# Copy and scaling moved ahead within a tile, two buffers in the drain, and another order of the first loads

## The edit

In the first stage x is loaded ahead of all weights; q and k weights have a semaphore of their own, and the waits for all eight loads become waits for the group that is used. The second halves of packed k and q are issued after the first half of q has landed. In the layers ScalarE copies `oU` ahead of the hT copies, and VectorE scales k ahead of the third value. In the last two rounds the w2 products go to `X` banks and not to `F[1]`, the parts of every second tile go to the space of `kT`, both gated products are VectorE's, and ScalarE loads the log-and-exp table no more.

```diff
@@ -99,6 +99,7 @@
     B = [bank("B0"), bank("B1")]
 
     s_w = sem("weights_loaded")
+    s_wqk = sem("qk_weights_loaded")
     s_w0 = sem("next_weights_loaded")
     s_x = sem("x_loaded")
     s_xr = [sem(f"x_rows_loaded{i}") for i in range(2)]
@@ -224,13 +225,15 @@
                 sp.dma_start(qk8[par][which][16 * t:16 * t + 16, :, ot], parts[which][:, part, ot]
                              ).then_inc(s_pack[par][which], 16)
 
-        for dst, name in ((wq, "Wq"), (wk, "Wk"), (wv, "Wv"), (wo, "Wo")):
+        load_x(0)
+        for dst, name in ((wq, "Wq"), (wk, "Wk")):
+            sp.dma_start(dst[:], w[name].rearrange("(k p) o -> p k o", p=P)).then_inc(s_wqk, 16)
+        sp.dma_start(bq[:], w["bq"]).then_inc(s_wqk, 16)
+        sp.dma_start(bk[:], w["bk"]).then_inc(s_wqk, 16)
+        for dst, name in ((wv, "Wv"), (wo, "Wo")):
             sp.dma_start(dst[:], w[name].rearrange("(k p) o -> p k o", p=P)).then_inc(s_w, 16)
-        sp.dma_start(bq[:], w["bq"]).then_inc(s_w, 16)
-        sp.dma_start(bk[:], w["bk"]).then_inc(s_w, 16)
         sp.dma_start(b_row[:, OUT], w["bo"].unsqueeze(0)).then_inc(s_w, 16)
         sp.dma_start(b_row[:, VALUE], w["bv"].unsqueeze(0)).then_inc(s_w, 16)
-        load_x(0)
         sp.wait_ge(s_bo, 5)
         for t in range(3):
             sp.dma_start(b_rows[t:t + 1], b_terms[0:1, t]).then_inc(s_bor, 16)
@@ -241,6 +244,7 @@
         sp.wait_ge(s_part, part_count(0, 2, 2))
         first_pack(sp, 1, slice(0, 1), FIRST, s_first)
         sp.wait_ge(s_part, part_count(0, 3, 2))
+        sp.wait_ge(s_first[0], PACKED_FIRST[0])
         first_pack(sp, 1, slice(0, CT), REST, s_rest)
         first_pack(sp, 0, slice(0, CT), REST, s_rest)
         if W0 is not None:
@@ -356,8 +360,8 @@
             nc.scalar.activation(ZI, ln_z[:], ACT.Exp, scale=-1.0).then_inc(s_zp, 1)
 
         nc.scalar.preload_act_table_set("natural_log_exp_and_others")
-        act.wait_ge(s_w, 16 * 8)
         evacuate_xT(0)
+        act.wait_ge(s_wqk, 16 * 4)
         for i, part in ORDER:
             part_of_qk(0, i, part)
         act.wait_ge(s_part, part_count(0, 3, 2))
@@ -411,7 +415,7 @@
 
     @block.vector
     def _(dve):
-        dve.wait_ge(s_w, 16 * 8)
+        dve.wait_ge(s_w, 16 * 4)
         rest = [b_row[0:1], b_rest[0:1, 0], b_rest[0:1, 1]]
         for t in range(3):
             if t:
@@ -608,9 +612,9 @@
             if pair == 1:
                 last.then_inc(s_z, 1)
 
-        pe.wait_ge(s_w, 16 * 8)
         pe.wait_ge(s_x, 16)
         transpose_x(0)
+        pe.wait_ge(s_wqk, 16 * 4)
         for i in range(4):
             for k in range(CT):
                 project_qk(0, i, k)
@@ -618,6 +622,7 @@
                 less_part(0, i, part)
         pe.wait_ge(s_pz, 1)
         pe.wait_ge(s_bor, 16 * 3)
+        pe.wait_ge(s_w, 16 * 4)
         for tile in range(TILES):
             for k in range(CT):
                 project_v(0, tile, k)
@@ -923,6 +928,19 @@
         h, t, d = ((0, 1, 2), (1, 0, 2), (1, 1, 2), (0, 0, 1))[w_]
         return h, t, d, n - d
 
+    def draining(n):
+        return n >= ALL_SEQS
+
+    def output_bank(n, w_):
+
+        return X[w_ % 2][:, 0:CH] if draining(n) else F[1][:, output_tile(n, w_)[1]]
+
+    spare_parts = [kT[:, part].rearrange("p b c q -> p (b c) q")[:, 0:CHUNKS] for part in range(2)]
+
+    def parts_of(n, t, part):
+
+        return spare_parts[part] if draining(n) and t == 1 else u_parts[:, part]
+
     def finished_half(n, w_):
 
         return (0 if w_ == 1 else 1), 2, n - 2
@@ -1064,15 +1082,19 @@
             if not seq_exists(m):
                 return
             pool.wait_ge(s_um[t], 2 * m + h + 1)
-            need(pool, s_w2, 4 * m + 2 * h + t)
-            nc.gpsimd.tensor_copy(u_parts[:, HIGH], of_gated(t, h)).then_inc(s_uh[t], 1)
+            if draining(n):
+                need(pool, s_w2, 4 * m + 2 * h + t - 1)
+                pool.wait_ge(s_S, 2 * ALL_TILES)
+            else:
+                need(pool, s_w2, 4 * m + 2 * h + t)
+            nc.gpsimd.tensor_copy(parts_of(n, t, HIGH), of_gated(t, h)).then_inc(s_uh[t], 1)
 
         def gated_low(n, w_):
             h, t, _, m = output_tile(n, w_)
             if not seq_exists(m):
                 return
             pool.wait_ge(s_uh[t], 2 * m + h + 1)
-            nc.gpsimd.tensor_tensor(u_parts[:, LOW], of_gated(t, h), u_parts[:, HIGH], ALU.subtract
+            nc.gpsimd.tensor_tensor(parts_of(n, t, LOW), of_gated(t, h), parts_of(n, t, HIGH), ALU.subtract
                                     ).then_inc(s_ul[t], 1)
 
         nc.gpsimd.memset(zero_col[:], 0.0).then_inc(s_c, 1)
@@ -1112,7 +1134,7 @@
                     rotate(T + 1)
                 if tile_exists(T + 1):
                     norms(T + 1, (w_ + 1) % 2)
-                if w_ % 2 == 1:
+                if w_ % 2 == 1 and not draining(n):
                     gated(pool, nc.gpsimd, n, w_, 1)
                 if w_ % 2 == 1:
                     h, d, m = finished_half(n, w_)
@@ -1235,11 +1257,11 @@
                     layernorm(T - 2, p, (w_ - 2) % TILES, par if w_ >= 2 else 1 - par)
                 if feed:
                     gate(T, 0, w_, layer)
-                if tile_exists(T + 1) or tile_exists(T - 2):
-                    evacuate_hT(T, w_)
                 if tile_exists(T - 1):
                     act.wait_ge(s_AV, T)
                     nc.scalar.activation(oU[:], M[:].rearrange("p (b q) -> p b q", q=P), ACT.Copy).then_inc(s_oU, 1)
+                if tile_exists(T + 1) or tile_exists(T - 2):
+                    evacuate_hT(T, w_)
                 if tile_exists(T - 2):
                     evacuate_hnT(T, n, w_, layer)
                 if live:
@@ -1260,7 +1282,7 @@
                                              ).then_inc(s_ge, 1)
                 if feed:
                     gate(T, 1, w_, layer)
-                if w_ % 2 == 0:
+                if w_ % 2 == 0 and not draining(n):
                     nc.scalar.preload_act_table_set("natural_log_exp_and_others")
                 if tile_exists(T + 1):
                     guess_norms(T + 1)
@@ -1431,14 +1453,16 @@
                     rot_products(T + 1, (w_ + 1) % TILES, layer(0 if w_ < 3 else 1))
                 if w_ % 2 == 0:
                     gated(dve, nc.vector, n, w_, 0)
+                    if draining(n):
+                        gated(dve, nc.vector, n, w_, 1)
                 if feed:
                     value(T, 1, w_, layer)
                 if live:
                     row_max(T, w_, 1)
+                if tile_exists(T + 1):
+                    scale_k(T + 1, 1 - p)
                 if feed:
                     value(T, 2, w_, layer)
-                if tile_exists(T + 1):
-                    scale_k(T + 1, 1 - p)
                 if finished(n, w_, layer):
                     final_norm(*finished(n, w_, layer))
                 if tile_exists(T - 1):
@@ -1461,7 +1485,7 @@
                     dve.wait_ge(s_w2, 4 * m + 2 * h + t + 1)
                     if t == 0 and not (isinstance(m, int) and m == 0):
                         dve.wait_ge(s_stored[h], 16 * m)
-                    nc.vector.tensor_tensor(xo[h][:, t], F[1][:, t], x2[pm][:, 2 * h + t], ALU.add).then_inc(s_xo, 1)
+                    nc.vector.tensor_tensor(xo[h][:, t], output_bank(n, w_), x2[pm][:, 2 * h + t], ALU.add).then_inc(s_xo, 1)
                 if split_at(n, w_) is not None:
                     split_low(split_at(n, w_))
 
@@ -1600,7 +1624,8 @@
                 need(pe, s_Fa, f)
             elif i == 1:
                 need(pe, s_Fa, f - 2)
-                need(pe, s_xo, T - 7)
+                if T <= ALL_TILES:
+                    need(pe, s_xo, T - 7)
             else:
                 pe.wait_ge(s_Fa, f - 1)
             size = HC if c < CHUNKS - 1 else GATE_AT + LAST
@@ -1687,13 +1712,13 @@
                     pe.wait_ge(s_ul[t], 2 * m + h + 1)
                     if (h, t) == (0, 0) and m % SEQS == 0:
                         pe.wait_ge(s_split, SPLITS.index(("w2", m // SEQS)) + 1)
-                    if feed:
+                    if draining(n):
+                        pe.wait_ge(s_xo, T - 8)
+                    else:
                         pe.wait_ge(s_Fa, 3 * (T - TILES) + 2)
-                    else:
-                        pe.wait_ge(s_xo, T - 7)
                     for c in range(CHUNKS):
                         for a, b in PART_PAIRS:
-                            last = nc.tensor.matmul(F[1][:, t], u_parts[:, a, c], w2[:, b, c],
+                            last = nc.tensor.matmul(output_bank(n, w_), parts_of(n, t, a)[:, c], w2[:, b, c],
                                                     start=(c == 0 and (a, b) == PART_PAIRS[0]),
                                                     stop=(c == CHUNKS - 1 and (a, b) == PART_PAIRS[-1]))
                     last.then_inc(s_w2, 1)
```

## What the kernel has to compute

```python
# x: 16 sequences of 512 tokens x 256 channels, fp32
x = layernorm(x + attention(x))     # 16 heads of 16; softmax over the HEADS (axis=1), then @ Wo.T + bo
y = x
for l in range(2):                  # two layers
    h = shift_token(y)              # second half of the channels comes from the token before
    q, k, v = split(h @ wqkv[l])    # 8 heads of 64
    q, k = l2norm(q) * q_scale[l], l2norm(k) * k_scale[l]
    q, k = rotary_xpos(q, k)
    y = y + local_attention(q, k, v) @ wo[l]      # window of 128, looks one window back
    h = layernorm(shift_token(y)) * ln_g[l] + ln_b[l]
    a, g = split(h @ w1[l] + b1[l])               # 682 hidden
    y = y + (a * gelu(g)) @ w2[l] + b2[l]
return layernorm(x + y)
```

## Baseline

| | before |
|---|---|
| median of three runs | 4078.71 us (4073.84 to 4080.69) |
| the profiled execution: its own time | 4080.16 us |
| its span | 4078.3 us |
| granted TensorE clock, mean | 0.988 |
| TensorE matmul busy | 3877.4 us (95%) |
| TensorE weight load busy | 3289.1 us (81%) |
| VectorE busy | 3042.1 us (75%) |
| ScalarE busy | 2907.3 us (71%) |
| GpSimd busy | 2497.7 us (61%) |

### One profiled run, no edit

The page is one execution under the profiler, slowest core; times in us unless marked ns, Lnnn a source line. Parts: engine busy times, 40 slices in busy tenths (PEclk is TensorE's granted clock), DMA queues, the critical chain, the costliest instruction groups (busy, mean ns, idle before and its releaser), DMA issues. The chain is left out here.

```text
span 4078.3 us, 97966 instructions
## 1 busy us (share of the span) xinstructions
PE 3877.4 (95%) x36832; PEld 3289.1 (81%) x36832; DVE 3042.1 (75%) x7287; ACT 2907.3 (71%) x7341; POOL 2497.7 (61%) x2360
## 2 busy tenths in 40 slices
PE   6999999999999779999999999999999999999997
PEld 4777777777777668888888888888888888888886
DVE  4888888888888766666666666666777777777775
ACT  4767767677776567777777777777777777777774
POOL 4999999999999834444444444444444444444444
PEclk9999999999999999999999999999999999999998
DMA  7453444444454001000000000010000100010000
GB/s 111 70 72 66 68 72 72 71 66 71 70 75 61 29 31 33 15 17 15 23 15 17 23 15 18 15 42 23 20 25 20 30 20 25 20 31 23 23 25 26
DMA packets 179338, 159.38 MB, mean 39 GB/s; under 512 B 22322, under 2 KB 177844, under 8 KB 178868
## 3 DMA queue, kind: packets, MB, share of 16 engines
q1 hardware_dynamic: 177716, 152.60, 20.5%
q10 hardware_dynamic: 1152, 0.52, 0.1%
HBM read 52.40 MB, written 25.17 MB: 19 GB/s over the span
## 5 line engine op out<-in xcount | busy, mean ns | idle before, releaser
L384 ACT ACTIVATE a_p<-a_S 128x512 f32<-128x512 f32 x1024 | 528.8, 603 | 217.8 <-PE a_S L574 217.8
L280 POOL TENSOR_TENSOR a_z<-a_p 128x1024 f32<-128x1024 f32 x256 | 604.9, 2363 | 100.7 <-ACT a_p L384 96.1
L1542 PE MATMUL b_X<-b_wqkv,b_hT 128*128 128x512 f32 x2304 | 650.6, 418 | 1.3 <-DVE b_hT L1367 1.3
L1611 PE MATMUL b_F<-b_hnT,b_w 128*128 128x256 f32 (+1 forms) x4224 | 587.1, 287 | 7.8 <-issue 5.8
L1611 PEld LDWEIGHTS b_F<-b_hnT,b_w 128*128 128x128 f32 (+1 forms) x4224 | 535.5, 188 | 20.5 <-issue 8.4
L1288 ACT ACTIVATE b_p<-b_S,b_nb 128x256 f32<-128x256 f32 (+1 forms) x1024 | 444.2, 446 | 144.0 <-DVE b_nb L1340 139.3
L1542 PEld LDWEIGHTS b_X<-b_wqkv,b_hT 128*128 128x128 f32 x2304 | 417.9, 190 | 100.5 <-issue 21.8
L448 DVE TENSOR_TENSOR a_p<-a_p,a_O 128x1536 f32<-128x1536 f32 x256 | 446.5, 1744 | 4.2 <-ACT a_O L356 3.6
L433 DVE TENSOR_REDUCE a_low_max<-a_S 128x128 f32<-128x1024 f32 x256 | 313.0, 1222 | 161.0 <-PE a_S L564 160.9
L1340 DVE CUSTOM_DVE_ANT_0 b_S<-b_S,b_masks,b_rn 128x256 f32<-128x256 f32 (+1 forms) x1024 | 400.1, 452 | 1.2 <-PE b_S L1562 1.2
L1352 DVE TENSOR_SCALAR b_a<-b_F,w_b 128x256 f32<-128x256 f32 (+1 forms) x384 | 183.8, 479 | 283.2 <-ACT b_g L1196 279.2
(11 more groups left out here) (158 smaller groups left out, 9196.5 us busy)
## 6 DMA issues: line engine op xcount, KB each, us to landing
a_q<-a_parts SPq DMA_DIRECT2D x256, 128.0 KB, 5.0
a_k<-a_parts SPq DMA_DIRECT2D x248, 128.0 KB, 5.1
a_x<-in_x SPq DMA_DIRECT2D x16, 512.0 KB, 4.1
a_xr<-in_x SPq DMA_DIRECT2D x64, 128.0 KB, 5.1
x_after_heads<-a_n SPq DMA_DIRECT2D x64, 128.0 KB, 2.8
b_x<-x_after_heads SPq DMA_DIRECT2D x16, 512.0 KB, 3.9
x_after_layer<-b_xo SPq DMA_DIRECT2D x32, 256.0 KB, 2.5
b_x<-x_after_layer SPq DMA_DIRECT2D x16, 512.0 KB, 4.0
```

The costliest lines, as they stand in the source:

```text
L280: nc.gpsimd.tensor_tensor(z8[:], e[:, 0:8], e[:, 8:16], ALU.add).then_inc(s_zt, 1)
L384: nc.scalar.activation(probs[u % NE][:, hs], S[:, hs], ACT.Exp, scale=HDIM ** -0.5).then_inc(s_exp, 1)
L1542: last = nc.tensor.matmul(X[i][:], hT_of(k, a), wqkv[:, b, k, i * INNER:(i + 1) * INNER], start=(k == 0 and (a, b) == PART_PAIRS[0]), stop ...
L1611: last = nc.tensor.matmul(F[i % 2][0:size, part], w1[:, a, k, col:col + size], hnT[:, b, k, hf * 2 * P:(hf + 1) * 2 * P], start=(k == 0 an ...
```

## Measured

The edit saved 2.2% of the run time.

The changed kernel takes 3987.89 us (median of four runs, 3986.35 to 3990.44) where the kernel before took 4079.7 us beside it: ratio 0.9778, 95% interval 0.9761 to 0.9795, so 92 us faster. The forecast was 3987 us.

What follows compares the result with a forecast made beforehand. TensorE was taken to bound the two layers, most of the run (3877 us busy of 4078). Gains of 70 + 7 + 15 = 92 us gave 3987 us, with a range of 3962 to 4022.

Steps and rivals of the forecast that it cites:

- 70, 7 and 15 us: Forecast gains in the two layers, at the beginning and at the end of the run, summing to 92 us.
- The claim that the copy would cost the hT copies nothing: In the layers, oU is copied while TensorE still transposes, so the three hT copies start about when they do now.
- The 10 us given back to waits for the low parts of hT: In the layers, 10 us of the gain was expected to return as waits that move to the hT low parts.
- The 80 us for the two waits together: In the layers, removing TensorE's waits for oU and scale_k was to gain about 80 us for all 128 tiles.
- 75 of the 97 us: Part of the two waits' weight-load idle in the profiled stretch of the layers that the forecast counted as gain.
- The 7 us at the beginning: First loads: x issued 3.7 us sooner and second halves kept out of the first ones' way, gaining 7 us.
- The 15 us at the end: Last output tiles: two buffers, other banks, both products on VectorE and no table loads let GpSimd and TensorE overlap, 15 us.
- The rival that did not come: In the layers, the oU copy delays hT copies, q projection and hidden matmul; near 4088 us; chance of slower 0.02.
- the 0.4 us in hand: Slack the forecast gave the q projection in each tile before a delay of the hT copies would hold it back.

## Looking back

### Why the prediction was right

The kernel was forecast at 3987 us and measured at 3987.89 us, a gain of 92 us by both. The main mechanisms were right, but that the sum fits within 1 us is luck: 70, 7 and 15 us were forecast for the layers, the beginning and the end, and the traces show 77.0, 4.1 and 12.35 us, so that a term too small and two too large cancelled.

**The main cause.** TensorE has no slack in the two layers, and it waited in nearly every tile for ScalarE's copy `oU` (115 waits in 117 tiles) and in seven tiles of ten for VectorE's scaling of k, both operations that stood too far back in their engine's order. With both orders put back the kernel took 4060.8 us instead of 3987.9 us: 72.9 us of the 92 us hang on them. The layers of that kernel took 3963.4 us in its trace, as before the change (3963.3 us), and 3886.3 us in the changed kernel, so nothing else in the change plays a part there. With only ScalarE's copy of `oU` put back it took 4016.66 us (28.8 us), with only VectorE's scaling of k put back 4031.26 us (43.4 us). The two add up, since each wait stands in a place of the tile of its own and taking one away leaves the other its full worth.

**The claim that the copy would cost the hT copies nothing.** It held but for a few hundredths of a microsecond. ScalarE copies `oU` (0.6 us) while it used to wait 0.54 us for TensorE's transposes, and the first hT copy starts 0.09 us behind the start of the scores before and 0.14 us after, on average over 100 tiles.

**The 10 us given back to waits for the low parts of hT.** Right in place and size. The scores are followed by the inverse sums 0.35 us sooner, but the step from those to the q projection grew from 0.385 to 0.443 us and the next one from 1.477 to 1.495 us; 0.076 us in 128 tiles is 10 us. The q projection now starts 0.11 us behind the last low part of hT, on average over 100 tiles, where it started 0.44 us behind it before.

**The 80 us for the two waits together.** Mis-sized, too small. The forecast held that the matmul idle time understates a wait and the weight-load idle time overstates it, took 75 of the 97 us for which the weight loads stood idle in 2370 us, and scaled them to 128 tiles. Spacing between groups of matmuls shows 0.37 us a tile for k and 0.35 us for `oU`, 92 us in 128 tiles. In the 117 tiles of that stretch this is 43 us for k, between 26.2 us of matmul idle and 46.3 us of weight-load idle, and 41 us for `oU`, between 32.0 and 50.8 us. So the bounds held and the point taken between them was too low. The matmul idle of the k wait is this row of the kernel before:

```profile
PE b_X L1643 <- DVE b_t L1322: 26.2, 85, 0.4
```

What a wait is worth in the end is another thing: the run that put k back lost 43.4 us, the one that put `oU` back 28.8 us, less than either idle figure, since 0.076 us a tile is given back behind it. Groups that follow without a wait overlap by their modelled ends (the q transposes last 0.60 us and the k transposes start 0.44 us after them), and the matmul idle does not count that overlap. The Trainium skill says in Perfetto Trace Analysis, section Identifying the Most-Contended Engine, that the matmul busy share is not a good measure of how close TensorE is to its roofline, because pipelined instructions look smaller in the trace, and names the busy share of LDWEIGHTS as one to use in its place. The trace agrees: the matmul idle at the two waits was 58.2 us in that stretch, and some 73 us came out of it (0.62 us in each of 117 tiles).

The 92 us less the 10 us given back would be 82 us, and the layers showed 77.0 us: tiles 13 to 112 became 62.5 us shorter, 0.625 us each, the first 13 only 5.9 us.

**The 7 us at the beginning.** Too large for this profiled execution: 4.1 us. x landed 4.1 us sooner, as forecast within 0.4 us. But TensorE's second q projection took 3.01 us there against 1.88 us before, and two small products ahead of it 0.61 us each against 0.39 us, so the last part of k was issued only 2.5 us sooner (29.93 against 32.41 us). Holding the second halves back was worth the rest: between that issue and the first scores lie 13.80 to 14.49 us in six kernels that hold them back, and 15.60 and 15.92 us in two that do not. In five other kernels with the same first stage the scores started between 41.92 and 44.23 us, that is 4.1 to 6.4 us sooner than before, so the 7 us lie above all of them.

**The 15 us at the end.** Too large. The forecast let the overlap, the products moved to VectorE and the missing table loads all count. With everything there put back the kernel took 3997.01 us, 9.1 us more, and with the second buffer and the other banks alone taken away 3997.01 us as well. So the gain hangs on the overlap of GpSimd's parts with TensorE's products; the products on VectorE and the missing table loads bring nothing without it, and what they add to it was not tried. Of the 12.35 us between the two traces 9.5 us belong to the change in the last rounds and 0.35 us to the `oU` order; the other 2.4 us or so go with the granted clock, which was 0.57 around the output projection of the last live tile before and 1.00 after, and are no gain of the change.

**The rival that did not come.** It said that the 0.6 us of the `oU` copy would delay the hT copies in full, hold back the q projection and, with a late value, the hidden matmuls, and end near 4088 us. The copies moved by 0.05 us, because the 0.6 us ran in time in which ScalarE was idle, and the step from the k transposes to the hidden matmuls fell from 0.40 to 0.36 us. Its price was never worked out: 0.6 us less the 0.4 us in hand would be 26 us in 128 tiles.

What stays open: why the granted clock fell around that output projection in the one profiled execution of the kernel before. It is not the waits ahead of it: a kernel with the same two waits of 0.78 us there kept the full clock and took 1.99 us for it, not 3.20 us.

### What to carry to other kernels

An engine that is idle in a quarter of the time can still hold the bound engine back in every tile, by the order of its program. Look for operations that another engine waits for and that stand behind one that itself waits, and move them into that wait. Price such a move by the distance between the starts of two groups of matmuls, with the wait and in a tile without it; then read from the next operation that the bound engine needs how much of it will be given back.

### What the runs showed of the hardware

- TensorE's early matmuls take another time from execution to execution. The four matmuls of the second q projection took 1.88 us in the kernel before and in four of the experiments, and 3.01, 3.14 and 3.27 us in the changed kernel and two others, though all of them but the kernel before have the same program for TensorE there. The first q projection, the same four matmuls in number and size, took 3.39 to 3.75 us, up to twice 1.88 us. The granted clock reads 1.00 from 8 to 32 us in all eight traces, so it does not show what made them slow. Among the kernels that share the whole first stage the first scores moved by 2.3 us.
- A w2 product of 18 matmuls took 2.3 us in the full pipeline and 3.3 to 4.2 us as the very last one of all eight traces, behind a wait of 2.1 to 2.9 us. In each of them the granted clock was 0.50, its lower level of 1.2 GHz, for a part of that product or all of it. With the second buffer away the last three products took 4.21 us each, at that level throughout. So TensorE is slower just where its product is on the path that ends the run.
- VectorE's scaling of k takes 0.68 us, but 2.1 us where it starts while GpSimd's product of value and gate runs. With the scaling moved ahead this happened in 60 of 128 tiles, and each time the scaling ended 0.54 to 0.56 us after GpSimd's product; in the other 68, and in all 128 tiles before the change, the two did not overlap. Two rows of the changed kernel:

```profile
2874.85 1.84 POOL L958 TENSOR_TENSOR b_u_second<-b_a,b_g 128x768 f32<-128x768 f32 x1
...
2875.13 2.11 DVE L1344 TENSOR_TENSOR b_t<-b_t,b_rn 128x512 f32<-128x512 f32 x1
```

This is most of the 100 us by which VectorE's busy time grew: it was 3042 us before, 3142 us after, and 3052 us with only the scaling put back. It cost TensorE nothing: the k transposes start 0.44 us behind the q transposes in each of 100 tiles after the change.
